# The stationary operand of a recurrent convolution kernel: from interleaved 64-column slots to a ring of neighbouring slots

**Trace summary.** The page is one execution under the profiler, slowest core; times in us unless marked ns, Lnnn a source line. Parts: engine busy times, 40 slices in busy tenths (PEclk is TensorE's granted clock), DMA queues, the critical chain, the costliest instruction groups (busy, mean ns, idle before and its releaser), DMA issues.

```text
span 1698.9 us, 23271 instructions
## 1 busy us (share of the span) xinstructions
PE 1568.6 (92%) x6796; PEld 1292.4 (76%) x6796; DVE 1169.7 (69%) x3357; ACT 1294.1 (76%) x3969; POOL 897.4 (53%) x1001
## 2 busy tenths in 40 slices
PE   0019999999999999999999999999999999999997
PEld 0007888888888888888888888888888888888886
DVE  7897666666666666666666666666666666666665
ACT  0027888888888888888888888888888888888886
POOL 0037666666666666666665454454454454445443
PEclk9999999999999999999999999999999999999999
DMA  9982323223232322222001434343343434344211
GB/s 350 373 265 75 112 77 110 92 95 111 77 112 75 112 87 100 102 85 75 1 1 38 167 113 167 124 156 138 142 157 123 168 114 165 130 150 149 75 57 56
DMA packets 61647, 207.02 MB, mean 122 GB/s; under 512 B 4176, under 2 KB 32848, under 8 KB 61520
## 3 DMA queue, kind: packets, MB, share of 16 engines
q1 hardware_dynamic: 61376, 205.54, 33.9%
q10 hardware_dynamic: 144, 0.00, 0.0%
HBM read 136.32 MB, written 69.21 MB: 121 GB/s over the span
## 4 chain that ended last, share of the span: by engine, by line
PE 91%; DMA 4%; DVE 3%; SPq 1%; ACT 0%; issue 0%; POOLq 0%; POOL 0%; ACTq 0%; DVEq 0%
PE bank L524 30%; PE bank L519 30%; PE bank L522 30%; DMA x_ring<-x_rows 2%; DMA d_ring<-x_rows 2%; DVE turn L379 1%; SPq L223 1%; DVE moments L390 0%; DVE d_ring L424 0%; DVE d_ring L427 0%; DVE w_lo L445 0%; DVE st_lo L431 0%; DVE turn L456 0%; ACT turn L353 0%; DVE d_ring L471 0%
## 5 line engine op out<-in xcount | busy, mean ns | idle before, releaser
L519 PE MATMUL bank<-w_hi,st_hi 128*128 128x512 f32 (+1 forms) x2264 | 888.4, 392 | 7.4 <-ACT st_hi L320 6.8
L524 PE MATMUL bank<-w_hi,st_lo 128*128 128x512 f32 (+1 forms) x2264 | 888.3, 392 | 0.9 <-DVE st_lo L431 0.6
L522 PE MATMUL bank<-w_lo,st_hi 128*128 128x512 f32 (+1 forms) x2264 | 887.5, 392 | 0.0
L344 ACT ACTIVATE turn<-turn 32x128 f32<-32x128 f32 x2256 | 701.4, 311 | 106.0 <-DVE turn L451 82.5
L293 POOL TENSOR_TENSOR st_lo<-d_ring,st_hi 128x256 fp32r<-128x256 f32 x558 | 404.2, 746 | 663.4 <-ACT st_hi L359 663.4
L456 DVE STREAM_TRANSPOSE turn<-bank 32x128 f32<-32x128 f32 x2256 | 708.7, 314 | 35.7
L519 PEld LDWEIGHTS bank<-w_hi,st_hi 128*128 128x128 f32 (+1 forms) x2264 | 430.7, 190 | 98.7 <-ACT st_hi L320 7.0
L524 PEld LDWEIGHTS bank<-w_hi,st_lo 128*128 128x128 f32 (+1 forms) x2264 | 430.5, 190 | 94.2 <-DVE st_lo L431 2.0
L522 PEld LDWEIGHTS bank<-w_lo,st_hi 128*128 128x128 f32 (+1 forms) x2264 | 430.7, 190 | 91.1 <-issue 1.0
L353 ACT ACTIVATE turn<-turn,bias_sb 128x128 f32<-128x128 f32 (+1 forms) x1132 | 364.3, 393 | 37.8 <-DVE turn L456 0.8
L359 ACT ACTIVATE st_hi<-d_ring 128x256 fp32r<-128x256 f32 x558 | 215.8, 438 | 137.8 <-DVE d_ring L471 137.8
(11 more groups left out here) (28 smaller groups left out, 81.1 us busy)
## 6 DMA issues: line engine op xcount, KB each, us to landing
x_ring<-x_rows SPq DMA_DIRECT2D x88, 768.0 KB, 7.0
out_rows<-x_ring SPq DMA_DIRECT2D x48, 768.0 KB, 4.1
down_rows<-d_ring SPq DMA_DIRECT2D x40, 768.0 KB, 4.1
d_ring<-down_rows SPq DMA_DIRECT2D x40, 768.0 KB, 5.6
d_ring<-x_rows SPq DMA_DIRECT2D x12, 1536.0 KB, 16.2
x_ring<-x_rows SPq DMA_DIRECT2D x8, 1536.0 KB, 16.4
d_ring<-w_t SPq DMA_DIRECT2D x16, 256.0 KB, 7.7
bias_sb<-bias ACTq DMA_DIRECT2D x1, 4.0 KB, 2.5
```

The lines of the kernel that those rows point to most:

```text
L344: final = act.activation(target(j, q, u), source(blocks, q, u), ACT.Copy)
L519: pe.matmul(out, stationary(st_hi, j, k), w_cols(w_hi, o, k), start=(n == 0), stop=False)
L522: pe.matmul(out, stationary(st_hi, j, k), w_cols(w_lo, o, k), start=False, stop=False)
L524: last = pe.matmul(out, stationary(st_lo, j, k), w_cols(w_hi, o, k), start=False, stop=final)
```

**Old kernel.**

| | us |
|---|---|
| three runs: median (lowest to highest) | 1700.72 (1700.69 to 1700.8) |
| the profiled execution, its own time | 1700.67 |
| its span from the first to the last instruction | 1698.9 |
| TensorE matmuls busy | 1568.6 |
| ScalarE busy | 1294.1 |
| VectorE busy | 1169.7 |
| GpSimd busy | 897.4 |

**Computes.**

```python
Wm = W[:, :, (kh - 1) // 2, 0]                       # 1024 x 1024
def step(carry, x):
    new = relu(einsum('oc,ncw->now', Wm, carry) + bb) + x
    return (new, new)
xs = moveaxis(gn(x), 2, 0)
_, ys  = scan(step, xs[0], xs[1:])                   # down
down   = concatenate([xs[:1], ys])
_, ys2 = scan(step, down[-1], down[:-1], reverse=True)   # up
out = x + moveaxis(concatenate([ys2, down[-1:]]), 0, 2)
```

**Change tried.**

`st_hi` and `st_lo` grow from 256 to 448 columns for each block: six slots of 64 neighbouring columns, and a seventh. Slot i % 6 takes step i. A step with i % 6 = 0 is written twice, into the seventh slot and into slot 0 (`places`). Job j reads from the last of the places of its first member, and so always 128 neighbouring columns (64 in the jobs with one member): slots 0 and 1, 1 and 2, and so on to 5 and 6. In `split_hi` and `split_lo` the instruction is issued once for each place, and only the last one signals. `product_of` takes its member's columns as a block of 64 neighbours in every job.

```diff
-SLOT_AT = ((0, 0), (0, 1), (P, 1), (P, 0))
-PAIR_AT = ((0, 2), (0, 1), (1, 2), (P, 1))
+SLOTS = 6
...
-        st_hi = sb("st_hi", [P, K, 2 * P], F32R)
-        st_lo = sb("st_lo", [P, K, 2 * P], F32R)
+        st_hi = sb("st_hi", [P, K, (SLOTS + 1) * Q], F32R)
+        st_lo = sb("st_lo", [P, K, (SLOTS + 1) * Q], F32R)
...
-        def slot(st, i, k0, k1):
-
-            base, parity = SLOT_AT[i % 4]
-            return st[:, k0:k1, base:base + P].rearrange("p k (c s) -> p k c s", s=2)[:, :, :, parity]
+        def places(i):
+
+            return (SLOTS, 0) if i % SLOTS == 0 else (i % SLOTS,)
+
+        def slot(st, at, k0, k1):
+            return st[:, k0:k1, at * Q:(at + 1) * Q]
...
-            if len(members(j)) == 1:
-                return slot(st, members(j)[0], k, k + 1).rearrange("p k c -> p (k c)")
-            base, step = PAIR_AT[j % 4]
-            return st[:, k, base:base + P] if step == 1 else st[:, k, base:base + 2 * P - base:2]
+            i = members(j)[0]
+            at = places(i)[-1]
+            return st[:, k, at * Q:at * Q + used(j)]
...
-            if j % 2 == 0:
-                half = 1 if SLOT_AT[i % 4][0] and len(members(j)) == 2 else 0
-                return channels[j % 2][:, :, half * Q:(half + 1) * Q]
-            parity = SLOT_AT[i % 4][1]
-            return channels[j % 2].rearrange("p k (c s) -> p k c s", s=2)[:, :, :, parity]
+            half = members(j).index(i)
+            return channels[j % 2][:, :, half * Q:(half + 1) * Q]
...
-                pool.tensor_tensor(slot(st_lo, i + CHUNKS, b * KB, (b + 1) * KB),
-                                  d_chunk(row_of(i), i % CHUNKS, b * KB, (b + 1) * KB),
-                                  slot(st_hi, i + CHUNKS, b * KB, (b + 1) * KB).bitcast(F32),
-                                  ALU.subtract).then_inc(lo_ready, 1)
+                for at in places(i + CHUNKS):
+                    final = pool.tensor_tensor(slot(st_lo, at, b * KB, (b + 1) * KB),
+                                               d_chunk(row_of(i), i % CHUNKS, b * KB, (b + 1) * KB),
+                                               slot(st_hi, at, b * KB, (b + 1) * KB).bitcast(F32), ALU.subtract)
+                final.then_inc(lo_ready, 1)
...
-                act.activation(slot(st_hi, i + CHUNKS, b * KB, (b + 1) * KB),
-                               d_chunk(row_of(i), i % CHUNKS, b * KB, (b + 1) * KB), ACT.Copy).then_inc(hi_ready, 1)
+                for at in places(i + CHUNKS):
+                    final = act.activation(slot(st_hi, at, b * KB, (b + 1) * KB),
+                                           d_chunk(row_of(i), i % CHUNKS, b * KB, (b + 1) * KB), ACT.Copy)
+                final.then_inc(hi_ready, 1)
```

**Effect.** The edit saved 1.3% of the run time.

The changed kernel takes 1678.22 us (median of 4 runs, 1678.13 to 1678.43) against 1700.72 (4 runs of before, 1700.69 to 1700.8). The ratio is 0.9868, with a 95% interval of 0.9855 to 0.988. The forecast was 1678.3. The runs of the two kernels do not overlap. The profiled execution took 1678.13, its span is 1676.3 (1698.9 before), the mean granted clock 0.999.

What follows compares the result with a forecast made beforehand. TensorE was taken as the bound, matmul count times pace. Span 1698.9 - 23.0 (reads) - 0.2 (job 4) + 0.8 (wait) = 1676.5, plus 1.8 outside the span gives 1678.3 us; range 1675 to 1687.

Steps and rivals of the forecast that it cites:

- The stationary reads: TensorE: with neighbouring columns every 128-column job takes 5.44 us, saving 23.0 us over 138 pairs and 0.2 in job 4.
- The reason given for it: TensorE: the matmul stream sets 0.2267 us; only the slower 128-column load at a step of two pushes past it.
- Rival 1: Stationary loads: step is not the cause, or bases at multiples of 64 columns cost the same; about 1701 or 1722; chance 0.10.
- The second copy on ScalarE: `split_hi`: an extra 0.34 us goes fully into the round, 5.64 in two jobs of six; cover shrinks to 0.16.
- The forecast lag of 0.3 us behind TensorE: Chain behind TensorE: lag rising to about 0.3 us after jobs 3 and 4 of each six, gone two jobs later.
- The wait at the start: Job 6, 15th matmul: TensorE waits 0.8 us for `lo`, delayed by second copies while the chain starts late.
- Rival 3: Way down: GpSimd runs into VectorE's add, about 0.94 us per collision, giving 1719 or 1697 us; chance 0.06.
- Rival 2: Chain behind TensorE becomes the bound a little, at 0.44 instead of 0.34 per copy: 1681 to 1683 us; chance 0.07.

Runs made afterwards that it cites:

- e2: Changed kernel with the stationary loads of jobs 8 to 281 reading a small constant tile, 128 columns at a step of two from column 0: 1722.12 us.
- e4: Changed kernel without the second copies; the seventh slot is filled once at the start, so some jobs multiply out-of-date data: 1677.92 us.
- e9: Changed kernel with jobs 16 to 281 loading only 64 columns of a constant tile, at a step of one: 1699.54 us.
- e10: Changed kernel with jobs 16 to 281 loading only 64 columns of a constant tile, at a step of two: 1678.26 us.
- e12: Changed kernel with stationary loads reading a constant tile, 128 columns at a step of one, from column 1 instead of 0: 1715.71 us.
- e1: Changed kernel with the stationary loads of jobs 8 to 281 reading a constant tile, 128 columns at a step of one from column 0: 1678.29 us.
- e5: Changed kernel with one more split-sized copy on ScalarE in every job, into a spare tile behind the real splits: 1679.0 us.
- e6: Changed kernel with two more split-sized copies on ScalarE in every job, into a spare tile: 1748.57 us.
- e3: Changed kernel with the stationary loads of jobs 8 to 281 reading a constant tile, 128 columns at a step of four from column 0: 1733.09 us.

**Why the prediction was right.**

**The stationary reads: right in size and place.** 23.0 us for 138 pairs was said, 22.99 came; 0.2 for job 4, 0.15 came. Loads of 188 ns in all jobs, both parities at 5.44 us. e2 shows the step as cause, e4 that the gain does not need the copies. (Rival 1 counts 142 odd jobs; there are 141, which changes nothing.)

**The reason given for it: half wrong.** The prediction held that 0.2267 is the pace of the matmul stream and that only a slower load pushes past it, and it took the last job's 64 columns as proof. The conclusion for 128 columns stood, but as an inference from the last job it was in part luck: the table above has paces that don't follow the load's duration, and the shortest loads (64 neighbours, e9) are not at 0.2267. That job 282 ran at it was a property of 64 columns at a step of two (e10). In the changed kernel it has neighbours and takes (1667.45 - 1662.16) / 23 = 0.2300. The risk was real: rival 1 asked whether a base never seen before costs something. Multiples of 64 columns do not, while column 1 would have taken back 37.4 us (e12 less e1).

**The second copy on ScalarE: the step that failed, without harm to the forecast.** The prediction said that the extra 0.34 goes fully into the round, 5.64 in two jobs of six, with 0.16 us of cover left. Timelines of the changed kernel in the catch-up, VectorE and then ScalarE:

```profile
155.69 0.76 DVE L471 TENSOR_TENSOR d_ring<-turn,xn 128x256 f32<-128x256 f32 x2 [1.41 <-ACT turn L351]
...
156.96 2.61 DVE L456 STREAM_TRANSPOSE turn<-bank 32x128 f32<-32x128 f32 x8
160.99 0.76 DVE L471 TENSOR_TENSOR d_ring<-turn,xn 128x256 f32<-128x256 f32 x2 [1.43 <-ACT turn L351]
...
166.29 0.87 DVE L471 TENSOR_TENSOR d_ring<-turn,xn 128x256 f32<-128x256 f32 x2 [1.41 <-ACT turn L351]
```

```profile
156.15 1.06 ACT L358 ACTIVATE st_hi<-d_ring 128x256 fp32r<-128x256 f32 x3 [0.49 <-DVE d_ring L471]
157.11 2.54 ACT L342 ACTIVATE turn<-turn 32x128 f32<-32x128 f32 x8
159.68 1.28 ACT L351 ACTIVATE turn<-turn,bias_sb 128x128 f32<-128x128 f32 x4
```

The relu of the same job in the kernel before:

```profile
159.67 1.29 ACT L353 ACTIVATE turn<-turn,bias_sb 128x128 f32<-128x128 f32 x4
```

Rounds 155.69 to 160.99 and to 166.29, 5.30 each, with three splits in both. Two covers had been overlooked. First, an instruction starts on ScalarE about 0.3 us behind the one before it, while that one is still shown as running (three splits in 1.06, and the moves at 157.11, ahead of the splits' end at 157.21). In the earlier trace rows the moves at 156.97 stood about 0.5 behind the second split's start: they waited for VectorE's transpose, with a spare of some 0.15. With the copy they start only 0.14 later. Second, the relu also waits for VectorE's own transposes, which end at 159.57. It starts at 159.68, against 159.67 before, although the moves now end at 159.65 instead of 159.54. That takes up the other 0.14. What sets the round is VectorE from L451 on; ScalarE had about a third of a microsecond to spare beside it: e5 shows one more copy hidden, e6 the next at 0.28. The forecast lag of 0.3 us behind TensorE was not there either: TensorE releases VectorE's L451 in 266 of 283 jobs. The time came out right all the same, since even a round of 5.64 would have stayed under TensorE's pace; the error shows in the next term.

**The wait at the start: right place, two thirds of the size.** 0.8 was said, 0.54 came, in job 6 at its 15th matmul. The difference is the 0.34 by which the chain was to be late: GpSimd began its two copies at 162.26, not at 162.64. This 0.26, less the 0.05 by which job 4 gave less than said, is the difference between the forecast span of 1676.5 and 1676.3.

**Rival 3: it happened twice, at about a tenth of its price.** The distance between GpSimd and the add was the round's 5.64 less 5.63. With a round of 5.30 they overlap. Timeline of GpSimd in the changed kernel:

```profile
162.26 2.13 POOL L291 TENSOR_TENSOR st_lo<-d_ring,st_hi 128x256 fp32r<-128x256 f32 x3 [1.32 <-ACT st_hi L358]
164.33 1.08 POOL L275 TENSOR_TENSOR xn<-x_ring,gn_mean 128x512 f32<-128x512 f32 x1
165.48 1.06 POOL L277 TENSOR_TENSOR xn<-xn,gn_rstd 128x512 f32<-128x512 f32 x1
```

L277 ends at 166.54, the add began at 166.29 and the pair took 0.87 instead of 0.76: an overlap of 0.25 for 0.11, again 0.14 less. It comes back at 198.16, six jobs on. Once TensorE sets the distance of two adds at 5.44, it is gone: from 208.9 us to the end of the way down no add takes more than 427 ns. The rule of the exclusive lock (the Trainium skill, SBUF — State Buffer, SBUF: two separate sides), by which the late one waits only for the remainder of the other, agrees with the three pairs shown, which had overlaps of 0.25, 0.64 and 0.95 us.

**Rival 2** needed a copy of over 0.42 in the round; the second copy, a third split in its job, is not in the round at all, and e6 shows that a fourth and a fifth split are.

**What to carry to other kernels.**

When one engine is busy all the time, look at the distance of its instructions and not only at their share: two paces in one trace, sorted by what differs between the instructions, are worth more than any wait. Here a read of the stationary operand at a step of two, or from column 1 of its tile instead of 0, cost 2 to 3% of a kernel bound by TensorE, and little but the pace showed it (loads of 193 ns and of 188). And before a copy on a neighbouring engine is put on the path, ask which operand each wait really ends with: the engine beside it may cover it twice.

**What the runs showed of the hardware that was not expected.**

- 64 neighbouring columns as stationary gave a slower stream (0.2300 us) than 64 at a step of two, or 128 neighbours (both 0.2267), though their load is the shortest, 134 ns.
- 128 neighbours from column 1 instead of 0 cost 0.0057 us a matmul with the load's duration unchanged at 188 ns.
- Loads shown with 310 ns, longer than the 235 ns between the starts of two matmuls, hold the stream back by only 0.0083 us each (e3 against e1).
- A pair of VectorE adds with two operands that meets a GpSimd operation takes longer by the overlap less 0.13 to 0.14 us (overlaps of 0.25, 0.64 and 0.95 us).
